# A rebuilt opening: clears and raw weights first, other query steps, samples on GpSimd, eight late weights

**Profile.** One profiled execution on the slowest core, in us unless ns is written; L12 is line 12 of the kernel. 1 busy time (PEld: TensorE's weight loads), 2 busy tenths in 40 slices (PEclk: granted clock), 3 DMA queues, 4 the chain that ended last, 5 costly groups with the idle time before them and its releaser, 6 DMA issues.

```text
span 228.3 us, 4848 instructions; the slowest of 8 cores (224.3 to 228.3 us)
## 1 busy us (share of the span) xinstructions
PE 200.6 (88%) x1313; PEld 146.5 (64%) x1313; DVE 159.0 (70%) x398; ACT 160.9 (70%) x296; POOL 48.6 (21%) x45
## 2 busy tenths in 40 slices
PE   6593199993999958968999999999999999999992
PEld 2472044672677734746778677888887888888881
DVE  4527788968688884785745756789688666666661
ACT  2115467893899749975869887888688777777750
POOL 4210002420202010020001234473222303333331
PEclk9999559999799999999999999999999999999999
DMA  4898055577155423222006210112110221111201
GB/s 93 197 264 321 4 187 165 144 276 247 37 135 148 111 80 98 92 96 92 4 16 224 88 38 13 45 47 47 46 49 4 92 46 49 46 47 47 92 0 49
DMA packets 15195, 22.11 MB, mean 97 GB/s; under 512 B 6161, under 2 KB 7857, under 8 KB 15169
## 3 DMA queue, kind: packets, MB, share of 16 engines
q1 hardware_dynamic: 13489, 20.14, 30.0%
q10 hardware_dynamic: 1680, 1.66, 2.4%
HBM read 18.09 MB, written 2.79 MB: 91 GB/s over the span
## 4 chain that ended last, share of the span: by engine, by line
PE 65%; DVE 14%; DMA 7%; issue 6%; ACT 3%; SPq 2%; DVEq 1%; ACTq 0%
PE bank L790 8%; PE bank L877 8%; PE bank L893 7%; PE bank L898 7%; PE bank L879 7%; PE bank L899 7%; PE bank L878 7%; PE bank L810 4%; DMA proj_w<-in_w_proj 3%; DMA diagonals<-parts 2%; PE bank L732 2%; DMA stage<-in_w 2%; DVE sums L1188 1%; SPq L375 1%; PE bank L726 1%
## 5 line engine op out<-in xcount | busy, mean ns | idle before, releaser
L1299 DVE TENSOR_TENSOR operands<-weightT,operands 128x512 fp32r<-128x512 f32 x72 | 55.9, 779 | 30.8 <-ACT operands L677 29.6
L673 ACT ACTIVATE weightT<-bank 128x512 f32<-128x512 f32 x72 | 43.1, 598 | 16.4 <-PE bank L879 15.3
L677 ACT ACTIVATE operands<-bank 128x512 fp32r<-128x512 f32 x72 | 42.7, 593 | 0.0
L790 PE MATMUL bank<-operands 128*128 128x512 f32 x144 | 39.7, 418 | 1.1 <-ACT x L604 1.0
L527 POOL TENSOR_TENSOR acc<-acc,work 128x512 f32<-128x512 f32 x15 | 25.5, 1703 | 60.4 <-DVE work L1322 60.4
L790 PEld LDWEIGHTS bank<-operands 128*128 128x128 f32 x144 | 26.2, 193 | 10.2 <-issue 5.5
L877 PE MATMUL bank<-xT_hi,w_hi 128*128 128x512 f32 x72 | 29.3, 407 | 0.1
L898 PE MATMUL bank<-operands,w_hi 128*128 128x512 f32 x72 | 28.6, 397 | 0.0
L893 PE MATMUL bank<-operands,w_hi 128*128 128x512 f32 x72 | 28.4, 395 | 0.0
L879 PE MATMUL bank<-xT_hi,w_lo 128*128 128x512 f32 x72 | 28.4, 395 | 0.0
L899 PE MATMUL bank<-operands,w_lo 128*128 128x512 f32 x72 | 28.4, 394 | 0.0
(11 more groups left out here) (203 smaller groups left out, 293.7 us busy)
## 6 DMA issues: line engine op xcount, KB each, us to landing
operands<-diagonals SPq DMA_DIRECT2D x16, 512.0 KB, 3.6
work<-gates_by_expert SPq DMA_DIRECT2D x16, 256.0 KB, 3.2
stage<-in_w SPq DMA_DIRECT2D x13, 256.0 KB, 8.2
diagonals<-operands SPq DMA_DIRECT2D x4, 512.0 KB, 10.0
moved<-in_w ACTq DMA_DIRECT2D x3, 256.0 KB, 3.0
xn<-in_w ACTq DMA_DIRECT2D x2, 256.0 KB, 5.0
diagonals<-parts SPq DMA_DIRECT2D x30, 4.0 KB, 2.5
moved<-xn SPq DMA_DIRECT2D x1, 420.0 KB
```

The costliest lines, as they stand in the source:

```text
L673: nc.scalar.activation(hid[:, n % NHID], ups[n % len(ups)][:], ACT.Silu)
L677: nc.scalar.activation(hid_hi[:, m % 2, k], ups[n % len(ups)][:], ACT.Silu).then_inc(s["hidden_hi"], 1)
L790: ins = nc.tensor.matmul(turn[n % NX][:], features[:, j % NF, cols], diagonal[:, j % ND, a * NH * HB:(a + 1) * NH * HB], start=a == 0, sto ...
L1299: V.tensor_tensor(hid_lo[:, m % 2, k], hid[:, n % NHID], hid_hi[:, m % 2, k].bitcast(F32), ALU.subtract).then_inc(s["hidden_lo"], 1)
```

**Starting point.**

| what | value |
|---|---|
| time, median of 3 | 232.67 us (232.36 to 233.43) |
| profiled execution | 229.8 us, span of the slowest core 228.3 us |
| TensorE busy | 200.6 us (88%) |
| VectorE busy | 159.0 us (70%) |
| ScalarE busy | 160.9 us (70%) |
| GpSimd busy | 48.6 us (21%) |
| DMA | 22.11 MB, mean 97 GB/s |

**Reference program.**

```python
x = x + attention(layernorm(x))
x = x + experts(layernorm(x))

# attention: each token samples 33 places around itself
wp = silu(x @ w_wave + b_wave).reshape(b, l, 3, 8)
freq, phase, decay = means over the heads of functions of wp
q = silu(x @ w_query + b_query).reshape(b, l, H, D)
sample_pos = centers + stride_grid * freq + phase       # stride_grid = -16..16
valid = (sample_pos >= 0) & (sample_pos < l)
rel = abs(stride_grid) * freq
qk = einsum('blhd,d->blh', q, key_weight)
scores = where(valid, qk * rel * SCALE, -inf)
env = exp(-rel / clip(decay, 0.1))
attn = softmax(scores) * env * valid;  attn /= attn.sum(-1) + 1e-8
out = einsum('blhsd,blhs->blhd', x[sample_pos], attn)
out = silu((out * sigmoid(silu(out @ w_se1 + b_se1) @ w_se2 + b_se2)) @ w_out)

# experts: one shared and eight routed, two of them weighted for each token
shared = silu(x @ shared_w1.T) @ shared_w2.T
selected = sum over e of gates[:, e] * (silu(x @ w1[e].T) @ w2[e].T)
```

**Change tried.** The queries are no longer projected from centred weights together with a keyed copy of them. The normalized rows are turned on TensorE, multiplied by the query weights with channels on partitions, read by ScalarE (a tanh and a biased copy), combined by VectorE, and summed by head and key in a small product. Biases and keys arrive as one row and are spread by TensorE instead of by a broadcast transfer. The clears of the scatter's DRAM and five raw weights are issued before the small weights. Rows are moved before the first scatter. The early low parts stand between the query steps; seven weights are early, three between windows, eight late, whose high part VectorE makes and whose low part GpSimd. Samples of tiles 2 to 7 are made on GpSimd. The second term of the sums is the first times an envelope. The first half's closing chain stands at listed slots, and gathers stand two slots later. The second warm-ups are gone.

```diff
-    EARLY, LATE = 9, 5
-    HIGH_AT = [3, 5, 8, 10]
-    LOW_AT = [4, 6, 9, 11]
-    CHAIN_SLOTS, CHAIN_CHUNKS = (0, 3, 7, 11, 12, 16, 20, 24, 28), (1,)
-    WARM_UPS, WARM_PROJECTION, WARM_AGAIN = 2, 1, 3
+    EARLY, LATE = 7, 8
+    FIRST_RAWS = 5
+    LATE_HIGH_AT = [1 + 3 * n for n in range(LATE)]
+    HIGH_AT = [1, 2, 3]
+    LOW_AT = [2, 3, 4]
+    QUERY_AT = {4: "keys", 5: "slopes", 12: "small weights", 14: "ends"}
+    CHAIN = (("pe", 0, 33), ("dve", 0, 38), ("pe", 1, 39), ("act", 1, 41), ...
+             ("pe", 9, 67), ("act", 9, 69))
+    GATHER_LATER = 2
+    WARM_UPS = 2
 # SyncE
-                sp.dma_start(vecs[:, 0:NW + D + NQ], vectors.partition_broadcast(P)).then_inc(s["proj_loaded"], 16)
+                sp.dma_start(proj_w[:], w_proj).then_inc(s["proj_loaded"], 16)
+                sp.wait_ge(s["zeroed"], 1)
+                for r in range(2):
+                    sp.dma_start(diag_dram[r], diagonal[:, 0].bitcast(F32)).then_inc(s["cleared"], 16)
+                for n in range(FIRST_RAWS):
+                    load_weights(n)
+                for r in range(2, 4):
+                    sp.dma_start(diag_dram[r], diagonal[:, ND - 1].bitcast(F32)).then_inc(s["cleared_odd"], 16)
                 (small weights)
+                for n in range(FIRST_RAWS, NRAW):
                     load_weights(n)
+                move_rows()
                 sp.wait_ge(s["cleared"], 32)
                 sp.wait_ge(s["parts_ready"], 1)
-                spread(sp, 0, (0,))
+                spread(sp, 0)
+                load_diagonal(0)
+                load_diagonal(1)
+                sp.wait_ge(s["cleared_odd"], 32)
+                spread(sp, 1)
 # GpSimd
+                sampled(slice(2, NT))
 # ScalarE
                 turned()
+                normalize(0)
                 waves()
+                turned_rows(0)
                 weights_high(0)
+                wave_parameters()
+                weights_high(1)
+                queries(0)
+                weights_low_first(0)
+                weights_high(2)
+                normalize(1)
+                weights_low_first(1)
+                turned_rows(1)
+                weights_high(3)
+                weights_low_first(2)
+                queries(1)
+                for n in range(4, EARLY):
+                    weights_high(n)
                     weights_low_first(n - 1)
+                weights_low_first(EARLY - 1)
 # TensorE
                 project()
-                for n in range(EARLY):
-                    weights_low_first(n)
-                pe.wait_ge(s["parts_ready"], 1)
-                warm_up(WARM_AGAIN, turn[2])
+                turn_rows(0)
+                weights_low_first(0)
+                queries(0)
+                weights_low_first(1)
+                sum_keys(0)
+                weights_low_first(2)
+                turn_rows(1)
+                weights_low_first(3)
+                queries(1)
+                for n in range(4, EARLY):
+                    weights_low_first(n)
 # VectorE
                 geometry()
+                keyed(0)
+                samples(slice(0, 2))
                 slopes(0)
-                extremes()
+                extremes(slice(0, 2))
                 for i in range(PIECES):
                     windows(0, i)
+                for j in range(2):
+                    top_features(j)
+                keyed(1)
+                for i in range(PIECES):
+                    stage_of(1, ROUND[i])
+                for j in range(2, 4):
+                    top_features(j)
+                dve.wait_ge(s["sampled"], 1)
+                extremes(slice(2, NT))
                 kept_strides()
                 ends(0)
-                for i in range(PIECES):
-                    windows(1, i)
-                small_weights()
+    def queries(i):                                   # ScalarE
+        act.wait_ge(s["q_done"], i + 1)
+        act.wait_ge(s["columns_ready"], 1)
+        nc.scalar.activation(tanh_q[i], mixed[i][:], ACT.Tanh, scale=0.5, bias=bias_q[:, 1:2])
+        nc.scalar.activation(query[i], mixed[i][:], ACT.Identity, bias=bias_q[:, 0:1]).then_inc(s["q_read"], 1)
+    def keyed(i):                                     # VectorE
+        dve.wait_ge(s["q_read"], i + 1)
+        V.scalar_tensor_tensor(query[i], tanh_q[i], 1.0, query[i], ALU.add, ALU.mult).then_inc(s["q_keyed"], 1)
+    def weights_high(n):                              # VectorE, late weights
+        raw_arrived(dve, n)
+        V.tensor_copy(w_hi[:, USE[n], :], raw[n]).then_inc(s["weights_hi_late"], 1)
```

More of the change, by code:

```diff
@@ L255, in build_program @@
         diag_loaded = [sem(f"diag_loaded_{i}") for i in range(ND)]
-        raw_loaded = [sem(f"raw_loaded_{i}") for i in range(NRAW)]
+        raw_loaded = [sem(f"raw_loaded_{i}") for i in range(NG)]
         x_dram = x.rearrange("(t p) c -> p t c", p=P)
@@ L291, in build_program @@
                 behind[j].append((step, hf))
-        ready = SLOTS_BEFORE[NJ // 2] - 1
-        behind_products = {ready + a: ("first half", n) for n, a in enumerate(CHAIN_SLOTS)}
+        chain_at = {n: [("first half", (who, part)) for who, part, slot in CHAIN if slot == n] for n in range(NS)}
         def attention_plan():
@@ L302, in attention_plan @@
                     steps += beside[n]
+                    steps += [("gather", t) for t in range(NT) if SLOTS_BEFORE[2 * t + 2] - 1 + GATHER_LATER == n]
+                    steps += [step for step in chain_at[n] if step[1][0] != "pe"]
                     j, i = SLOTS[n]
@@ L308, in attention_plan @@
                     j, i = SLOTS[n]
[L309 to L312, removed]
+                    if n == NS - 1:
+                        steps.append(("gather", NT - 1))
+                    steps += [step for step in chain_at[n] if step[1][0] == "pe"]
             return steps
@@ L363, in weights_low_done, with columns_of, spread @@
                 eng.wait_ge(s["weights_lo"], n + 1 - NSTAGED)
+        def columns_of(t):
+            return slice(0, P * max(window(2 * t)[3], window(2 * t + 1)[3]))
         def raw_arrived(eng, n):
-            eng.wait_ge(raw_loaded[n % NRAW], 16 * (n // NRAW + 1))
-        def spread(eng, t, halves=(0, 1)):
-            for b in halves:
+            eng.wait_ge(raw_loaded[n], 16)
+        def spread(eng, t):
+            for b in range(2):
                 for f in range(2):
@@ L397, in _ @@
                     sp.dma_start(dst, src).then_inc(s["small_loaded"], 16)
[L399 to L402, removed]
+                for n in range(FIRST_RAWS, NRAW):
                     load_weights(n)
[L404 to L405 removed]
                 def move_rows():
[L409 removed]
+                    sp.wait_ge(s["xn_ready"], 2)
                     for a in range(2):
@@ L422, in load_diagonal @@
                                  ).then_inc(diag_loaded[j % ND], 16)
+                move_rows()
                 sp.wait_ge(s["cleared"], 32)
                 sp.wait_ge(s["parts_ready"], 1)
-                spread(sp, 0, (0,))
[L427 to L431, removed]
+                spread(sp, 0)
[3 more added lines that the diff above has]
+                spread(sp, 1)
+                for j in range(2, NJ):
+                    if j % 2 and (j + 1) // 2 < NT:
                         t = (j + 1) // 2
@@ L437, in _ @@
                         spread(sp, t)
-                    if j == 3:
-                        move_rows()
                     load_diagonal(j)
-                    if 2 <= j < 2 + NSTAGED - NRAW:
-                        load_weights(j - 2 + NRAW)
+                    if j == 2:
+                        for n in range(NRAW, NSTAGED):
+                            load_weights(n)
+                sp.wait_ge(s["wide_ready"], 2)
+                for n in range(NSTAGED, NSTAGED + OF_SUMS):
+                    load_weights(n)
                 for hf in range(2):
@@ L455, in _ @@
                                      ).then_inc(gates_loaded[m % 2], 16)
+                        if m == 2:
+                            sp.wait_ge(s["mixed_slot"], NS)
+                            for n in range(NSTAGED + OF_SUMS, NG):
+                                load_weights(n)
                 sp.wait_ge(s["summed"], NE)
@@ L531, in _ @@
                     reciprocal_root(slice(i * NTH, (i + 1) * NTH), (s["var_ready"], i + 1), "rstd_ready")
+                sampled(slice(2, NT))
                 for what, n in plan:
-                    if what == "windows" and 2 <= n[0] < NT and n[1] == 0:
+                    if what == "weights low" and n >= NSTAGED:
+                        weights_low(n)
+                    elif what == "windows" and 2 <= n[0] < NT and n[1] == 0:
                         strides_of(n[0])
[L535 to L539, removed]
+                    elif (what, n) in (("first half", ("pool", 4)), ("second half", 4)):
                         hf = what == "second half"
@@ L708, in _ @@
```

(42 more changed lines are left out.)

330 lines of the change are left out of this document (161 added, 169 removed).

**Predicted.** The prediction took TensorE's queue to hold the slots' start, then VectorE and ScalarE to set their end. VectorE's 5.4 us shed plus 2 us from the projection made 7 to 8 us; 7 us off gave 225.7 us, range 221 to 231.

**Outcome.** Faster: a run takes 4.0% less time than it did.

The changed kernel takes 222.26 us (median of 5 runs, 221.53 to 224.65); the kernel before takes 232.67 us. The ratio is 0.9601, 95% interval 0.955 to 0.9652: 10.4 us less. All medians and ratios in this text leave out executions in which the cores of a die ran slower than the others at a lower clock.

What follows compares the result with a forecast made beforehand.

Steps and rivals of the forecast that it cites:

- TensorE is held by the ninth weight and the warm-up: Opening: TensorE's queue (nine low parts, warm-up) delays the attention slots; without it first exponents come near 32 us, 10 us earlier.
- The projection gives perhaps 2 us: Opening: the projection, which waited to 8.9 us for its weights, gives perhaps 2 us of the 10 us earlier exponents.
- The end follows what VectorE and ScalarE shed: Attention slots: VectorE is busy 8.50 of 10 us, ScalarE 8.58, so their removed work sets the end; VectorE loses 5.4 us.
- VectorE is 7 to 8 us ahead: Slots: VectorE's 5.4 us of removed work and 2 us from the earlier projection put it 7 to 8 us ahead.
- ScalarE sheds three conversions: ScalarE loses three weight conversions and half of the sums' exponentials, and takes on four query copies; no size given.
- late weights fit in the experts' gaps: Experts' part, bound by TensorE: eight late weights converted by VectorE and GpSimd fit in their gaps; no size given.
- The slower way: Late raw weight behind the clears delays query chain and first scatter; late weights delay VectorE among experts: near 235 us; slower 0.08.

**Why the prediction was right in direction and range, and short in size.**

The forecast was 225.7 us, 7 us off the time; measured were 222.26 us and 10.4 us.

**Main cause.** The time fell because VectorE, ScalarE and the transfer queue have less to do between the first slopes (which VectorE makes from waves and queries, and which the attention slots need) and the experts. Two pieces carry most of it. Putting back only the three weights that moved among the experts (five split there instead of eight) takes the changed kernel from 222.3 to 227.4 us, 5.1 us more; putting back only the separately made second term of the sums takes it to 225.9 us, 3.6 us more. With both put back, and the low parts of the weights made behind the query steps instead of between them (which cost nothing alone, 221.3 us), the changed kernel takes 229.3 us: 7.0 of the 10.4 us are gone. VectorE's busy time in the stretch fell from 71.0 to 65.2 us, ScalarE's from 69.1 to 63.7 us, and the stretch from 90.5 to 82.5 us, while the experts' part stayed at 112.9 us. The other 3.4 us are not attributed. About 2.3 us of them stand in the median of the eight cores (224.9 us in that kernel, 227.2 us in the kernel before), 1.2 us of these between the first slopes and the last slot; the rest is that the slowest core is nearer to the others. Removing the broadcast of the vectors and the keyed weights makes the opening earlier and more even between cores (the wave products started at 9.0 to 13.7 us before, at 7.1 to 11.1 us after), and the time is that of the slowest core; that this is where they are was not tried.

**TensorE's clock, which the prediction left out.** It works with the waits, and some of each price above is its. In the run with the second term put back TensorE was granted 1.2 GHz for 3.4 us or more in the middle of the slots on seven of eight cores, where the changed kernel kept 2.4 GHz; the core that kept it there too was 0.8 us faster in that part. With the three weights put back all cores had such a fall in the same place. In a part of the slots where TensorE multiplies without a pause, 3.4 us at 1.2 GHz cost 1.5 us (12.5 us against 11.0 us for the same work on two cores of one kernel). The clock alone does not make the result: with the old places of the closing chain and the gathers five cores had 3.4 us at 1.2 GHz late in the slots and the kernel took 221.3 us.

**"TensorE is held by the ninth weight and the warm-up; the first exponents come near 32 us, 10 us earlier."** The place was right, the size too large: 33.5 us, 7 us earlier (median of the cores; 42.3 to 33.7 us on the core whose rows the prediction used), and the first product only 3 us earlier, as the slots then waited for the loads of the diagonal matrices. An earlier start was not enough by itself. The kernel before with eight early weights and no warm-up starts its exponents 3 us earlier and ends the slots no earlier (91.2 us from the first slopes either way): it was 0.9 us ahead two tiles before the end, and lost that while TensorE was granted 1.2 GHz for 2.7 to 5.9 us on six cores. In the changed kernel TensorE's queue in the opening is dear: with nine early weights and the warm-up it takes 231.9 us, by a wait of 8.3 to 12.5 us for the ninth.

**"The projection gives perhaps 2 us."** This step failed. The wave products started 2.5 us earlier (11.3 to 8.8 us, median), but the first slopes came at 22.5 us instead of 22.7 us. The new query path is longer: the rows are normalized, turned, copied, multiplied, read twice by ScalarE, joined by VectorE and summed on TensorE, with weights' conversions between. The lead of the projection went into it; how it splits over these steps was not measured, except that the conversions between them cost about 1 us (the slopes are scattered 0.9 to 1.1 us earlier without them).

**"The end follows what VectorE and ScalarE shed; VectorE is 7 to 8 us ahead."** The direction was right: VectorE has 5.8 us less work in the stretch, ScalarE 5.4 us less, and the stretch is 8.0 us shorter. The sum behind 7 to 8 us was not: it was 5.4 us of removed work and 2 us from the projection, and the 2 us did not come, while the late weights, which it did not count, brought 5.1 us. That the total came within 3.4 us of the measured one is partly luck. The pieces also don't add in the kernel before. The second term as an envelope gave nothing there alone (ratio 1.0017), and 1.2 us with eight early weights. It took away a wait of 3.5 us behind ScalarE and made the one for VectorE in the closing chain longer (1.7 to 4.4 us), yet most of its lead of 3.0 us was lost later: 1.3 us of it in the last two tiles, where TensorE was now granted 1.2 GHz for 3.4 us on every core. So the price of a piece depends on the other waits in the kernel and on the clock behind them.

**"ScalarE sheds three conversions; late weights fit in the experts' gaps."** That they fit was right: the experts' part took 112.9 us, before 112.8 us. Their worth was the mis-sized term: listed without a number and let go against other work, while it measured 5.1 us. With them put back VectorE has 2.35 us more work and ScalarE 1.1 us more before the experts. A second part comes through the queue: three more raw weights are issued ahead of a scatter and a diagonal's load, and TensorE's waits on diagonals go from 4.6 to 6.2 us (median of the cores; 2.6 to 6.9 us on one of them). A third is the clock (above). How the 5.1 us split among the three was argued from these numbers, not isolated.

**The slower way: a raw weight that lands late holds up the query chain, late weights hold up VectorE among the experts, near 235 us.** Neither happened: ScalarE waited for no raw weight in the opening, and the experts' part kept its length. The queue did matter in another place: TensorE's waits on the loads of the diagonal matrices, absent before, take 1.9 to 6.7 us.

Where the placements went: putting back the old places of the first half's closing chain and of the gathers gave 221.3 us, so their listed slots add nothing that shows.

**What to carry to other kernels.**

When several engines are each busy four fifths of a stretch, take work out of that stretch, into one where the other engine is the limit, and price it there: here three weights moved among the TensorE-bound experts gave 5.1 us though total busy time stayed the same. An undo from the new kernel and a single step from the old one answer different questions; the same piece measured 3.6 us in the one and nothing in the other, where its lead was lost again before the slots ended. Look at TensorE's granted clock beside every wait: two cores of one kernel can differ by 1.5 to 2.7 us in the same work, and a difference of that size between kernels may be nothing else. A load that is issued early but needed late is not free: ask which small, urgent transfer stands behind it in the same queue.

**What the runs showed of the hardware that was not expected.**

Small transfers wait behind large ones of the same issuing engine. The first scatter of 32-byte pieces on core 2 landed 1.91 us after its last issue; the moves of rows ahead of it were nearly through (the 16 DMA engines were busy 0.15 of the time from 27 to 28 us). The second was issued right behind two loads of 512 KB, which kept the engines busy 0.97 and 0.83 of the time from 32 to 34 us, and landed after 4.51 us (3.07 us in the kernel before, where the two loads were through by 32 us). The Trainium skill, "DMA: Bandwidth & Descriptors", section "Queues, rings and completion order", says that each of the 16 DMA engines takes the descriptors of the issuing engine's queue in the order of its ring. The traces agree with it as far as these landings go.

VectorE and GpSimd get in each other's way. The same 128x512 operation on queries takes 0.69 us with GpSimd idle, and 0.87 to 0.98 us on the five cores where it began while one of GpSimd's operations on samples ran:

```profile
18.01 0.98 DVE L1072 SCALAR_TENSOR_TENSOR x<-weightT,x 128x512 f32<-128x512 f32 x1 [1.56 <-ACT x L621]
...
28.59 0.69 DVE L1072 SCALAR_TENSOR_TENSOR sums<-sums 128x512 f32<-128x512 f32 x1
```

GpSimd's timeline around the first of them:

```profile
17.92 0.52 POOL L529 TENSOR_TENSOR pos<-pos,token 128x198 f32<-128x198 f32 x1
18.62 0.94 POOL L530 TENSOR_SCALAR valid<-pos 128x198 f32<-128x198 f32 x1 [0.18 <-POOL pos L529]
```

The Trainium skill, "SBUF — State Buffer", section "SBUF: two separate sides", says that the two engines share one pair of ports, and that when VectorE reads two inputs from SBUF and GpSimd reads SBUF too, the one that starts first holds the pair for its whole instruction. The traces agree on who is held up. Here VectorE's operation begins while GpSimd's runs and is longer by 0.29 us (GpSimd's has 0.43 us left, and spans on GpSimd are rough). On the other three cores VectorE's began behind one of GpSimd's or in its last 0.15 us; it took 0.69 to 0.71 us there, and GpSimd's next operation, 0.52 us elsewhere, took 0.78 to 0.96 us.

TensorE's granted clock fell to 1.2 GHz inside the slots on some cores of a kernel and stayed at 2.4 GHz on others, behind a wait of the same length (2.9 us in the kernel before with eight early weights). What it costs follows from the work: 3.4 us of it cost 1.5 us where TensorE has no pause, and 0.8 us in a part of the slots where it has some.
